# Edge counting of a graph kernel: per-group sums added on GpSimd, against sums kept in PSUM per tile

## The chip, the cores and the metric

One core of a Trainium2 chip. The metric is the device time of one execution in microseconds (us), the median of several runs. Engines are named as in the profile: PE is TensorE's matmul side, PEld its weight loads, DVE is VectorE, ACT is ScalarE, POOL is GpSimd, SP is SyncE, which issues most DMAs. A "q" after the name (DVEq, PEldq, SPq) marks what the engine's sequencer does: register arithmetic, loads of a register from memory, branches, DMA issues.

## The reference, cut to what matters

The model runs 1250 nodes with 512 features and 20000 edges through four layers: a SAGE layer, an attention and expert layer, a graph attention layer and a small MLP. The edges come sorted by their destination. Every graph layer sums over edges, as here:

```python
neigh_sum = jax.ops.segment_sum(x[edge_src], edge_dst, num_segments=n)
```

The kernel never gathers rows per edge. It counts, once, how many edges run from each source to each destination, in a 1250 x 1250 matrix `count`, and every later layer uses this matrix in matmuls or as a mask.

## The kernel before, in words

The program is a row of blocks, and each block ends in a barrier of all engines. `index_edges` (line 85) and `count_edges` (line 206) come first, then `sage` (line 391 on), attention, routing, experts, the graph attention and the last MLP.

**Tiles and groups.** The destinations are cut into T = 10 tiles of P = 125 nodes. The edges of one tile lie next to each other in the sorted list, some 2000 of them. They are cut into groups of 128 x CHUNKS edges, CHUNKS = 6, so 768 edges in a group, and a group into 6 chunks of 128 edges. The number of groups is fixed at GROUPS = 36 by the worst case (line 26); the groups that no tile needs read padding that matches no node. With the inputs here 30 groups hold edges.

**`index_edges`** loads the edge lists, writes them back to DRAM as floats with padding, and works out on DVE, in a chain of small linked operations (lines 175 to 203), for every group its tile (`group_tile`, `tile_base`) and where its edges begin (`group_offset`). POOL makes constants, among them `node_no` (0 to 1249 in each partition, int16, line 153), and clears the 125 x 11 x 1250 float matrix `keep.count` (line 158). SP issues the loads of x and of two weight matrices, and the writing of zeros to a 4.6 MB DRAM tensor (line 137).

**`count_edges`** makes for each chunk two one-hot matrices and multiplies them on PE: `hot_dst` (128 edges x 125 nodes of the tile) are the weights, `hot_src` (128 edges x 1250 nodes) moves in three pieces of 512, 512 and 226 columns (line 330). The sum over the 6 chunks of a group stays in PSUM.

- SP loads a group's edges into `ends[:, u]`, u being the group's number modulo 2, when DVE has done the group two before (lines 230 to 241). It first reads the offset into a register (`value_load`, line 231).
- DVE makes `near`, the destination minus the tile's first node (line 286), and `hot_src` with one comparison of `node_no` for each chunk (line 296). A ring of 12 slots in `hot_src` is handed back by PE through `hot_free`.
- ACT makes `hot_dst` as relu(1 - |node - near|): six activations of 125 columns (line 253) and one of 750 (line 256), and copies a group's sums out of PSUM into `moved` (line 263).
- POOL reads the group's tile into a register (line 313) and adds `moved` to that tile's rows of `count`, 125 x 1250 floats (line 317).
- PE starts a group when `hot_dst` is there, and a chunk when its `hot_src` is there (lines 324 to 340).

DVE is not made to wait for POOL by any semaphore. Two copies of `moved` and of the PSUM sums let the stages of two groups overlap.

Of the kernel before, what the change touches and what calls it, by code (L numbers as in the profile page):

```python
# [5 lines left out]
ALU = mybir.AluOpType  # L6
# [15 lines left out]
CHUNKS = 6  # L22
# [62 lines left out]
def index_edges(b, keep):  # L85
# [3 lines left out]
    with ExitStack() as ctx:  # L89
# [20 lines left out]
        offset = b.sb(ctx, "offset", [128, GROUPS])  # L110
        counts = b.ps(ctx, "counts", [128, T])
# [8 lines left out]
        with nc.Block() as block:  # L120
# [21 lines left out]
            def _(pool):  # L142
# [10 lines left out]
                pool.iota(keep.node_no[:], [[1, NODES]], base=0, channel_multiplier=0).then_inc(const_ok, 1)  # L153
# [4 lines left out]
                pool.memset(keep.count[:], 0.0).then_inc(ident_ok, 1)  # L158
# [9 lines left out]
            def _(v):  # L168
# [24 lines left out]
                link(v.tensor_scalar(keep.tile_base[:], tile_of[:], float(P), None, ALU.mult))  # L193
# [9 lines left out]
                link(v.tensor_copy(keep.group_tile[:], tile_of[0:1, :]))  # L203

def count_edges(b, keep):
# [3 lines left out]
    with ExitStack() as ctx:  # L210
        ends = b.sb(ctx, "edge_ends", [128, 2, 2, CHUNKS])
        near = b.sb(ctx, "near", [128, 2, CHUNKS])
        hot_src = b.sb(ctx, "hot_src", [128, RING, NODES], BF16)
        away = b.sb(ctx, "away", [128, CHUNKS, P])
        hot_dst = b.sb(ctx, "hot_dst", [128, 2, CHUNKS, P], BF16)
        sums = b.ps(ctx, "sums", [128, 2, 2048])
        ends_in = [b.sem(ctx, f"ends_in{u}") for u in range(2)]
        near_ok = b.sem(ctx, "near_ok")
        hot_ok = b.sem(ctx, "hot_ok")
        hot_free = b.sem(ctx, "hot_free")  # L220
        away_ok = b.sem(ctx, "away_ok")
        dst_ok = b.sem(ctx, "dst_ok")
        moved = b.sb(ctx, "moved", [P, 2, NODES])
        moved_ok = b.sem(ctx, "moved_ok")
        sums_added = b.sem(ctx, "sums_added")
        with nc.Block() as block:

            @block.sync
            def _(sp):
                def load(m, u):  # L230
                    at = sp.value_load(keep.group_offset[0:1, bass.ds(m, 1)], min_val=0, max_val=EDGES)
                    sp.dma_start(ends[:, u], keep.edges[:, bass.ds(at, GROUP)].rearrange("e (p c) -> p e c", p=128)
                                 ).then_inc(ends_in[u], 16)

                load(0, 0)
                load(1, 1)
                with sp.Fori(1, GROUPS // 2) as i:
                    for u in range(2):

                        sp.wait_ge(hot_ok, CHUNKS * (2 * i + u - 1))  # L240
                        load(2 * i + u, u)

                sp.wait_ge(keep.zeros_out, 16)

            @block.scalar
            def _(act):
                def hots(m, u):

                    act.wait_ge(near_ok, m + 1)

                    act.wait_ge(dst_ok, m)
                    for c in range(CHUNKS):
                        ins = act.activation(away[:, c], keep.node_no[:, 0:P], ACT.Abs, bias=near[:, u, c:c + 1], scale=-1.0)
                    ins.then_inc(away_ok, 1)
                    act.wait_ge(away_ok, m + 1)
                    act.activation(hot_dst[:, u], away[:], ACT.Relu, bias=keep.ones[:, 0:1], scale=-1.0).then_inc(dst_ok, 1)

                def move(m, u):

                    act.wait_ge(hot_free, RING + CHUNKS * (m + 1))  # L260

                    act.wait_ge(sums_added, m)
                    act.activation(moved[:, u], sums[0:P, u, 0:NODES], ACT.Copy).then_inc(moved_ok, 1)  # L263

                hots(0, 0)
                hots(1, 1)
                move(0, 0)
                with act.Fori(1, GROUPS // 2) as i:
                    for u in range(2):

                        act.wait_ge(hot_free, RING + CHUNKS * (2 * i + u - 1))
                        hots(2 * i + u, u)
                        move(2 * i + u - 1, 1 - u)
                move(GROUPS - 1, 1)

            @block.vector
            def _(v):
                v.sem_inc(hot_free, RING)

                def nears(m, u, k):  # L280

                    v.wait_ge(ends_in[u], 16 * k + 16)
                    if not isinstance(m, int) or m >= 2:

                        v.wait_ge(dst_ok, m - 1)
                    v.tensor_scalar(near[:, u], ends[:, u, 1], keep.tile_base[:, bass.ds(m, 1)], None,
                                    ALU.subtract).then_inc(near_ok, 1)

                def hots(m, u, k):

                    for c in range(CHUNKS):
                        if c == CHUNKS - 1 and not (isinstance(m, int) and m == GROUPS - 1):
                            nears(m + 1, 1 - u, k + u)

                        v.wait_ge(hot_free, CHUNKS * m + c + 1)
                        v.tensor_scalar(hot_src[:, CHUNKS * u + c], keep.node_no[:], ends[:, u, 0, c:c + 1], None,  # L296
                                        ALU.is_equal).then_inc(hot_ok, 1)

                nears(0, 0, 0)
                hots(0, 0, 0)  # L300
                with v.Fori(0, GROUPS // 2 - 1) as i:
                    hots(2 * i + 1, 1, i)
                    hots(2 * i + 2, 0, i + 1)
                hots(GROUPS - 1, 1, GROUPS // 2 - 1)

            @block.gpsimd
            def _(pool):
# [2024 lines left out]
```

## Time and profile before

| what | us |
|---|---|
| median of 3 runs (2274.53 to 2279.76) | 2277.01 |
| span of the profiled execution | 2277.8 |
| `index_edges`, to the barrier | 0 to 28 |
| waiting for the first edges | 28 to 49.9 |
| `count_edges`, DVE at work | 49.9 to 242 |
| last sums moved and added, barrier | to 251.9 |
| everything after | 251.9 to 2277.8 |

The profiled execution has no time of its own beside its span; the span lies 0.8 us above the median of the runs, and inside their spread. Over the whole span PE is busy 79%, DVE 49%, ACT 32%, POOL 16%. Such shares average over stages of quite different kinds. The counting stage is under a tenth of the span, so what the change is worth has to be read in the window from 28 to 252 us alone.

### The profile page before, as it was taken

What the parts mean: (1) busy time and instruction counts of PE and PEld (TensorE: products, weight loads), DVE (VectorE), ACT (ScalarE), POOL (GpSimd) and SP (SyncE); (2) the same over time, 40 slices, a digit from 0 to 9 for tenths busy, and PEclk for the clock granted to TensorE, in tenths of its full rate; (3) what the DMA queues carried; (4) which work ended last, traced back from release to release, by engine and by line L of the source; (5) the groups of instructions that cost most, each with busy time, mean ns of one, the idle gap of its engine ahead of it and who ended that gap; (6) DMA issues with size and microseconds to landing.
All of it is one profiled execution on the core that took longest, in us unless ns stands there. A gap on an engine that the chain in (4) does not pass through costs nothing. (4 is left out here: it accounts for less than half of the span.)

```text
span 2277.8 us, 23120 instructions
## 1 busy us (share of the span) xinstructions
PE 1790.6 (79%) x7199; PEld 952.6 (42%) x7200; DVE 1117.3 (49%) x1647; ACT 737.6 (32%) x1309; POOL 363.6 (16%) x193
## 2 busy tenths in 40 slices
PE   0777699789999999998499999999918004777778
PEld 0444444345656566664344444444413001222245
DVE  4999724714434343445211111111055696999951
ACT  1776403104434343431011111111101006787732
POOL 2555203300000000003200000000023003444420
PEclk9988899889999999999599999999958557999969
DMA  5000103210000000004355127420052202011010
GB/s 171 1 1 1 47 22 92 65 32 10 1 10 0 9 0 0 1 1 182 106 198 225 43 99 306 170 97 18 9 137 86 83 31 73 30 44 44 1 38 8
DMA packets 87569, 141.82 MB, mean 62 GB/s; under 512 B 37122, under 2 KB 45466, under 8 KB 83418
## 3 DMA queue, kind: packets, MB, share of 16 engines
q1 hardware_dynamic: 77994, 126.81, 16.2%
q10 hardware_dynamic: 5040, 9.18, 1.2%
q0 software_dynamic: 4480, 5.14, 1.0%
q8 instruction: 30, 0.49, 0.1%
q14 instruction: 25, 0.20, 0.0%
HBM read 117.10 MB, written 24.00 MB: 62 GB/s over the span
## 5 line engine op out<-in xcount | busy, mean ns | idle before, releaser
L1853 PE MATMUL gat_sums<-weight,w_now 125*65 125x512 f32 (+1 forms) x480 | 195.2, 547 | 87.1 <-ACT weight L1808 86.2
L1350 PE MATMUL up<-w,y 128*128 x544 | 240.5, 600 | 6.4 <-issue 4.6
L1373 PE MATMUL down<-w,o 128*128 x544 | 236.4, 592 | 3.2 <-ACT o L1411 3.2
L868 PE MATMUL scores<-k_t,q_t 128*125 128x512 f32 (+1 forms) x480 | 220.5, 548 | 4.3 <-ACT probs L926 4.3
L330 PE MATMUL sums<-hot_src,hot_dst 128*125 128x512 bf16 (+1 forms) x648 | 142.7, 379 | 95.6 <-DVE hot_src L296 69.3
L1411 ACT ACTIVATE o<-hid_turned,b_now 128x128 f32<-128x128 f32 x272 | 71.9, 415 | 414.6 <-PE hid_turned L1360 414.6
L1888 DVE SCALAR_TENSOR_TENSOR far<-shift_rows,minus_now,far 125x1250 f32<-125x1250 f32 x80 | 179.3, 2269 | 15.1 <-ACT far L1780 14.3
L1874 POOL TENSOR_TENSOR far<-far,worth 125x1250 f32<-125x1250 f32 x32 | 120.6, 3769 | 273.3 <-DVE far L1888 273.3
L296 DVE TENSOR_SCALAR hot_src<-node_no,edge_ends 128x1250 bf16<-128x1250 int16 x216 | 160.3, 809 | 0.3 <-PE sums L330 0.2
L810 PEld LDWEIGHTS turned<-ident,probs 125*125 125x125 f32 x800 | 118.0, 187 | 100.8 <-issue 61.1
L1350 PEld LDWEIGHTS up<-w,y 128*128 128x128 f32 x544 | 102.9, 192 | 134.2 <-issue 134.2
L914 ACT ACTIVATE probs_t<-turned 125x500 f32<-125x500 f32 (+1 forms) x160 | 77.3, 483 | 252.2 <-PE turned L810 252.1
L1449 DVE COPY y<-up 128x512 f32<-128x512 f32 x68 | 47.0, 691 | 223.4 <-PE up L1350 223.4
L1373 PEld LDWEIGHTS down<-w,o 128*128 128x128 f32 x544 | 102.0, 190 | 125.4 <-issue 125.4
L1853 PEld LDWEIGHTS gat_sums<-weight,w_now 125*65 125x65 f32 x480 | 63.5, 144 | 216.5 <-issue 127.2
L330 PEld LDWEIGHTS sums<-hot_src,hot_dst 128*125 128x125 bf16 x648 | 88.3, 152 | 149.7 <-DVE hot_src L296 55.0
L810 PE MATMUL turned<-ident,probs 125*125 125x125 f32 x800 | 131.7, 279 | 9.5 <-DVE probs_t L984 5.7
L830 PE MATMUL mixed<-probs_t,vals_now 125*64 125x125 f32 x1600 | 135.0, 284 | 0.4 <-DVE mixed_t L968 0.4
L1695 DVE CUSTOM_DVE_ANT_0 masked<-no_edge,src_halves 125x1250 bf16<-125x1250 bf16 x80 | 119.4, 1562 | 30.2 <-DMA src_halves<-halves_rows 30.2
L974 DVE TENSOR_REDUCE top<-scores 125x1 f32<-125x1250 f32 x80 | 116.1, 1451 | 21.8 <-PE scores L868 21.8
L317 POOL TENSOR_TENSOR count<-moved,count 125x1250 f32 x36 | 103.2, 2867 | 132.4 <-ACT moved L263 83.0
L984 DVE COPY probs_t<-turned 125x500 f32<-125x500 f32 x80 | 54.3, 679 | 139.3 <-PE turned L810 139.3
(297 smaller groups left out, 2312.5 us busy)
## 6 DMA issues: line engine op xcount, KB each, us to landing
w<-in_L_ffn_W SPq DMA_DIRECT2D x16, 4096.0 KB, 15.3
shift_rows<-shifts_rows SPq DMA_DIRECT2D x16, 610.4 KB
worth_rows<-worth_part SPq DMA_DIRECT2D x10, 610.4 KB
worth<-worth_rows SPq DMA_DIRECT2D x1, 6103.5 KB
src_halves<-halves_rows SPq DMA_DIRECT2D x8, 610.4 KB
slots_in<-zeros SPq DMA_DIRECT2D x1, 4608.0 KB, 26.9
y<-slots_in ACTq DMA_DIRECT2D x18, 256.0 KB, 2.8
slots_out<-y ACTq DMA_DIRECT2D x17, 256.0 KB, 2.1
```

The lines of the kernel that those rows point to most:

```text
L296: v.tensor_scalar(hot_src[:, CHUNKS * u + c], keep.node_no[:], ends[:, u, 0, c:c + 1], None, ALU.is_equal).then_inc(hot_ok, 1)
L330: ins = pe.matmul(sums[0:P, u, c0:c0 + w], hot_dst[:, u, c], hot_src[:, CHUNKS * u + c, c0:c0 + w], start=(c == 0), stop=(c == CHUNKS - 1))
L810: ins = pe.transpose(turned[0:P, P * s:P * s + P], probs[:, k % 2, P * (s0 + s):P * (s0 + s) + P], keep.ident[0:P, 0:P])
L830: ins = pe.matmul(mixed[rows, 0:P], vals_now[:, s, h], probs_t[:, (2 * t + h) % 4, s], start=(s == 0), stop=(s == T - 1), tile_position=(0 ...
L868: ins = pe.matmul(scores[0:P, h, c0:c0 + w], q_t[:, h, P * t:P * t + P], k_t[:, c0:c0 + w], start=True, stop=True)
L974: v.tensor_reduce(top[:, at], scores[0:P, k % 2, 0:NODES], AX.X, ALU.max).then_inc(max_ok, 1)
L1350: ins = pe.matmul(up[:, f % 2], rows_t[:, c], w[:, c, 512 * f:512 * f + 512], start=(c == 0), stop=(c == C - 1))
L1373: ins = pe.matmul(down[:], hid_t[:, f], w[:, f], start=(f == 0), stop=(f == FB - 1))
L1695: v.tensor_tensor_reduce(out=masked[:, n % 2], in0=keep.no_edge[:, t], in1=src[:, h % 2], scale=1.0, scalar=LOWEST, op0=ALU.add, op1=ALU.m ...
L1853: ins = pe.matmul(sums[0:WIDE, u, c0:c0 + w], w_now[:, u, s], weight[:, j % 2, c0:c0 + w], start=(s == 0), stop=(s == T - 1))
L1874: pool.tensor_tensor(to, to, keep.worth[:, j % T], ALU.add).then_inc(worthy_ok[1], 1)
L1888: v.scalar_tensor_tensor(to, rows[:, u, 0], minus_now[:, u, s, 0:1], to, ALU.add, ALU.min).then_inc(near_ok, 1)
```

## The change

- CHUNKS is 4, so a group is 512 edges; GROUPS becomes 50 by the same formula, and 50 x 4 = 200 chunks are made where 36 x 6 = 216 were. 41 groups hold edges with these inputs.
- The sums of a tile stay in PSUM over all its groups: two halves of three banks, tile t using half t mod 2. Both halves are cleared by ACT with a copy of zeros at the start; every matmul accumulates (`start=False`). When a tile's last chunk is done, ACT copies its sums to `count` and clears the half.
- POOL's additions, `moved` and the clearing of `count` are gone. POOL writes `nothing`, 125 x 1250 zeros.
- `hot_dst` is one DVE comparison per chunk of a slice of `node_no` (lengthened to 1375) that begins at 125 x tile, so `near` and the eight activations per group are gone.
- The loop over groups reads from memory into registers: on SP the offset and the number of clears to wait for, on DVE the tile, on PE the half.
- All groups' edges have a place of their own in SBUF. SP loads a group when the load two before has landed and the tile two before has been cleared.

The diff, without the extra SBUF declarations:

```diff
@@ -19,7 +19,7 @@
 C = D // 128
 EPS = 1e-5
 
-CHUNKS = 6
+CHUNKS = 4
 RING = 2 * CHUNKS
 GROUP = 128 * CHUNKS
 
...
@@ -150,12 +153,11 @@
                           allow_small_or_imprecise_dtypes=True).then_inc(const_ok, 1)
                 pool.iota(group_no[:], [[1, GROUPS]], base=0, channel_multiplier=0,
                           allow_small_or_imprecise_dtypes=True).then_inc(const_ok, 1)
-                pool.iota(keep.node_no[:], [[1, NODES]], base=0, channel_multiplier=0).then_inc(const_ok, 1)
+                pool.iota(keep.node_no[:], [[1, NODES + P]], base=0, channel_multiplier=0).then_inc(const_ok, 1)
                 pool.memset(keep.ident[:], 0.0).then_inc(ident_ok, 1)
                 pool.wait_ge(ident_ok, 1)
                 pool.affine_select(out=keep.ident[:], in_=keep.ident[:], compare_op=ALU.not_equal, fill=1.0,
                                    base=0, pattern=[[-1, 128]], channel_multiplier=1).then_inc(ident_ok, 1)
-                pool.memset(keep.count[:], 0.0).then_inc(ident_ok, 1)
 
             @block.tensor
             def _(pe):
@@ -190,7 +192,6 @@
                 link(v.tensor_tensor(past[:], group_no[:].unsqueeze(2).to_broadcast([128, GROUPS, T]),
                                      ends[:, 1:T + 1].unsqueeze(1).to_broadcast([128, GROUPS, T]), ALU.is_ge))
                 link(v.tensor_reduce(tile_of[:], past[:], AX.X, ALU.add))
-                link(v.tensor_scalar(keep.tile_base[:], tile_of[:], float(P), None, ALU.mult))
 
                 link(v.tensor_scalar(shift[:], past[:, :, 0], -1.0, 1.0, ALU.mult, ALU.add))
                 link(v.tensor_scalar(offset[:], shift[:], first[:, 0:1], None, ALU.mult))
@@ -201,6 +202,16 @@
                 link(v.tensor_scalar(offset[:], offset[:], float(EDGES), 0.0, ALU.min, ALU.max))
                 link(v.tensor_copy(keep.group_offset[:], offset[0:1, :]))
                 link(v.tensor_copy(keep.group_tile[:], tile_of[0:1, :]))
+                link(v.tensor_scalar(odd[:], tile_of[0:1, :], 1.0, None, ALU.add))
+                link(v.tensor_copy(keep.group_need[:], odd[:]))
+
+                link(v.tensor_reduce(odd[:], past[0:1, :, 0:T:2], AX.X, ALU.add))
+                link(v.tensor_reduce(even[:], past[0:1, :, 1:T:2], AX.X, ALU.add))
+                link(v.tensor_tensor(odd[:], odd[:], even[:], ALU.subtract))
+                link(v.tensor_copy(keep.group_half[:], odd[:]))
+
+                link(v.tensor_scalar(chunk_end[:], ends[0:1, 1:T + 1], float(CHUNKS), float(RING), ALU.mult, ALU.add))
+                link(v.tensor_copy(keep.chunk_end[:], chunk_end[:]))
 
 
 def count_edges(b, keep):
@@ -208,135 +219,93 @@
 
     nc = b.nc
     with ExitStack() as ctx:
-        ends = b.sb(ctx, "edge_ends", [128, 2, 2, CHUNKS])
-        near = b.sb(ctx, "near", [128, 2, CHUNKS])
+        ends = b.sb(ctx, "edge_ends", [128, GROUPS, 2, CHUNKS])
         hot_src = b.sb(ctx, "hot_src", [128, RING, NODES], BF16)
-        away = b.sb(ctx, "away", [128, CHUNKS, P])
-        hot_dst = b.sb(ctx, "hot_dst", [128, 2, CHUNKS, P], BF16)
-        sums = b.ps(ctx, "sums", [128, 2, 2048])
+        hot_dst = b.sb(ctx, "hot_dst", [128, RING, P], BF16)
+        nothing = b.sb(ctx, "nothing", [P, NODES])
+
+        sums = b.ps(ctx, "sums", [128, 2, 3 * 512])
         ends_in = [b.sem(ctx, f"ends_in{u}") for u in range(2)]
-        near_ok = b.sem(ctx, "near_ok")
+        nothing_ok = b.sem(ctx, "nothing_ok")
+        cleared = b.sem(ctx, "sums_cleared")
         hot_ok = b.sem(ctx, "hot_ok")
         hot_free = b.sem(ctx, "hot_free")
-        away_ok = b.sem(ctx, "away_ok")
-        dst_ok = b.sem(ctx, "dst_ok")
-        moved = b.sb(ctx, "moved", [P, 2, NODES])
         moved_ok = b.sem(ctx, "moved_ok")
-        sums_added = b.sem(ctx, "sums_added")
         with nc.Block() as block:
 
             @block.sync
             def _(sp):
-                def load(m, u):
-                    at = sp.value_load(keep.group_offset[0:1, bass.ds(m, 1)], min_val=0, max_val=EDGES)
-                    sp.dma_start(ends[:, u], keep.edges[:, bass.ds(at, GROUP)].rearrange("e (p c) -> p e c", p=128)
-                                 ).then_inc(ends_in[u], 16)
-
-                load(0, 0)
-                load(1, 1)
-                with sp.Fori(1, GROUPS // 2) as i:
+                for u in range(2):
+                    sp.sem_inc(ends_in[u], 16)
+                with sp.Fori(0, GROUPS // 2) as i:
                     for u in range(2):
-
-                        sp.wait_ge(hot_ok, CHUNKS * (2 * i + u - 1))
-                        load(2 * i + u, u)
+                        m = 2 * i + u
+
+                        sp.wait_ge(ends_in[u], 16 * i + 16)
+                        need = sp.value_load(keep.group_need[0:1, bass.ds(m, 1)], min_val=1, max_val=T + 1)
+                        at = sp.value_load(keep.group_offset[0:1, bass.ds(m, 1)], min_val=0, max_val=EDGES)
+                        sp.wait_ge(cleared, need)
+                        sp.dma_start(ends[:, bass.ds(m, 1)].rearrange("p a e c -> p (a e) c"),
+                                     keep.edges[:, bass.ds(at, GROUP)].rearrange("e (p c) -> p e c", p=128)).then_inc(ends_in[u], 16)
 
                 sp.wait_ge(keep.zeros_out, 16)
+
+            @block.gpsimd
+            def _(pool):
+                pool.memset(nothing[:], 0.0).then_inc(nothing_ok, 1)
 
             @block.scalar
             def _(act):
-                def hots(m, u):
-
-                    act.wait_ge(near_ok, m + 1)
-
-                    act.wait_ge(dst_ok, m)
-                    for c in range(CHUNKS):
-                        ins = act.activation(away[:, c], keep.node_no[:, 0:P], ACT.Abs, bias=near[:, u, c:c + 1], scale=-1.0)
-                    ins.then_inc(away_ok, 1)
-                    act.wait_ge(away_ok, m + 1)
-                    act.activation(hot_dst[:, u], away[:], ACT.Relu, bias=keep.ones[:, 0:1], scale=-1.0).then_inc(dst_ok, 1)
-
-                def move(m, u):
-
-                    act.wait_ge(hot_free, RING + CHUNKS * (m + 1))
-
-                    act.wait_ge(sums_added, m)
-                    act.activation(moved[:, u], sums[0:P, u, 0:NODES], ACT.Copy).then_inc(moved_ok, 1)
-
-                hots(0, 0)
-                hots(1, 1)
-                move(0, 0)
-                with act.Fori(1, GROUPS // 2) as i:
-                    for u in range(2):
-
-                        act.wait_ge(hot_free, RING + CHUNKS * (2 * i + u - 1))
-                        hots(2 * i + u, u)
-                        move(2 * i + u - 1, 1 - u)
-                move(GROUPS - 1, 1)
+                act.wait_ge(nothing_ok, 1)
+                for half in range(2):
+
+                    act.activation(sums[0:P, half, 0:NODES], nothing[:], ACT.Copy).then_inc(cleared, 1)
+                for t in range(T):
+                    done = act.value_load(keep.chunk_end[0:1, t:t + 1], min_val=RING, max_val=RING + CHUNKS * GROUPS)
+
+                    act.wait_ge(hot_free, done)
+                    act.wait_ge(cleared, t + 2)
+                    act.activation(keep.count[:, t], sums[0:P, t % 2, 0:NODES], ACT.Copy).then_inc(moved_ok, 1)
+                    act.wait_ge(moved_ok, t + 1)
+                    act.activation(sums[0:P, t % 2, 0:NODES], nothing[:], ACT.Copy).then_inc(cleared, 1)
 
             @block.vector
             def _(v):
                 v.sem_inc(hot_free, RING)
 
-                def nears(m, u, k):
-
-                    v.wait_ge(ends_in[u], 16 * k + 16)
-                    if not isinstance(m, int) or m >= 2:
-
-                        v.wait_ge(dst_ok, m - 1)
-                    v.tensor_scalar(near[:, u], ends[:, u, 1], keep.tile_base[:, bass.ds(m, 1)], None,
-                                    ALU.subtract).then_inc(near_ok, 1)
-
                 def hots(m, u, k):
 
+                    tile = v.value_load(keep.group_tile[0:1, bass.ds(m, 1)], min_val=0, max_val=T)
+                    v.wait_ge(ends_in[u], 16 * k + 32)
                     for c in range(CHUNKS):
-                        if c == CHUNKS - 1 and not (isinstance(m, int) and m == GROUPS - 1):
-                            nears(m + 1, 1 - u, k + u)
-
-                        v.wait_ge(hot_free, CHUNKS * m + c + 1)
-                        v.tensor_scalar(hot_src[:, CHUNKS * u + c], keep.node_no[:], ends[:, u, 0, c:c + 1], None,
+                        if c % 2 == 0:
+
+                            v.wait_ge(hot_free, CHUNKS * m + c + 2)
+                        at = ends[:, bass.ds(m, 1), :, c:c + 1].rearrange("p a e c -> p (a e c)")
+                        v.tensor_scalar(hot_dst[:, CHUNKS * u + c], keep.node_no[:, bass.ds(P * tile, P)], at[:, 1:2], None, ALU.is_equal)
+                        v.tensor_scalar(hot_src[:, CHUNKS * u + c], keep.node_no[:, 0:NODES], at[:, 0:1], None,
                                         ALU.is_equal).then_inc(hot_ok, 1)
 
-                nears(0, 0, 0)
-                hots(0, 0, 0)
-                with v.Fori(0, GROUPS // 2 - 1) as i:
-                    hots(2 * i + 1, 1, i)
-                    hots(2 * i + 2, 0, i + 1)
-                hots(GROUPS - 1, 1, GROUPS // 2 - 1)
-
-            @block.gpsimd
-            def _(pool):
-                pool.sem_inc(sums_added, 1)
-
-                def add(m, u):
-
-                    pool.wait_ge(moved_ok, m + 1)
-                    row = pool.value_load(keep.group_tile[0:1, bass.ds(m, 1)], min_val=0, max_val=T)
-
-                    pool.wait_ge(sums_added, m + 1)
-                    to = keep.count[:, bass.ds(row, 1), :].rearrange("p a n -> p (a n)")
-                    pool.tensor_tensor(to, moved[:, u], to, ALU.add).then_inc(sums_added, 1)
-
-                with pool.Fori(0, GROUPS // 2) as i:
+                with v.Fori(0, GROUPS // 2) as i:
                     for u in range(2):
-                        add(2 * i + u, u)
+                        hots(2 * i + u, u, i)
 
             @block.tensor
             def _(pe):
+                pe.wait_ge(cleared, 2)
+
                 def group(m, u):
-                    pe.wait_ge(dst_ok, m + 1)
+                    half = pe.value_load(keep.group_half[0:1, bass.ds(m, 1)], min_val=0, max_val=1)
+                    to = sums[0:P, bass.ds(half, 1)].rearrange("p a n -> p (a n)")
                     for c in range(CHUNKS):
                         pe.wait_ge(hot_ok, CHUNKS * m + c + 1)
                         for c0, w in COLS:
-                            ins = pe.matmul(sums[0:P, u, c0:c0 + w], hot_dst[:, u, c], hot_src[:, CHUNKS * u + c, c0:c0 + w],
-                                            start=(c == 0), stop=(c == CHUNKS - 1))
+                            ins = pe.matmul(to[:, c0:c0 + w], hot_dst[:, CHUNKS * u + c], hot_src[:, CHUNKS * u + c, c0:c0 + w],
+                                            start=False, stop=True, skip_group_check=True)
                         ins.then_inc(hot_free, 1)
 
-                group(0, 0)
-                group(1, 1)
-                with pe.Fori(1, GROUPS // 2) as i:
+                with pe.Fori(0, GROUPS // 2) as i:
                     for u in range(2):
-
-                        pe.wait_ge(moved_ok, 2 * i + u - 1)
                         group(2 * i + u, u)
...
-            keep.count = b.sb(stage, "count", [P, T + 1, NODES])
+            keep.count = b.sb(stage, "count", [P, T, NODES])
```

## Rows read from the trace of the kernel before

**Rows 1.** Busy time of every engine, 50 to 247 us, with granted clock and DMA.

```profile
core 0: us, PE busy (x) PEld busy (x) DVE busy (x) ACT busy (x) POOL busy (x), PEclk, DMA share, GB/s
...
50.00:247.00 197.00, 142.59 (x648) 88.34 (x648) 186.38 (x252) 136.90 (x287) 100.81 (x35) 0.90 0.02 1
```

**Rows 2.** Groups of instructions by line, 50 to 252 us.

```profile
L296 DVE TENSOR_SCALAR hot_src<-node_no,edge_ends 128x1250 bf16<-128x1250 int16 x216 | 160.3, 809 | 0.3 <-PE sums L330 0.2
L317 POOL TENSOR_TENSOR count<-moved,count 125x1250 f32 x36 | 103.2, 2867 | 132.4 <-ACT moved L263 83.0 <-issue 45.3 <-POOL count L317 4.2
L286 DVE TENSOR_SCALAR near<-edge_ends,tile_base 128x6 f32<-128x6 f32 x36 | 31.1, 863 | 33.2 <-DMA edge_ends<-edge_lists 33.2
```

**Rows 3.** Timeline, 225 to 262 us: start, length, engine, line, operation.

```profile
228.04 2.81 DVE L296 TENSOR_SCALAR hot_src<-node_no,edge_ends 128x1250 bf16<-128x1250 int16 x6
...
231.09 3.41 PE L330 MATMUL sums<-hot_src,hot_dst 128*125 128x512 bf16 x18 [1.72 <-ACT hot_dst L256]
231.23 0.23 DVE L286 TENSOR_SCALAR near<-edge_ends,tile_base 128x6 f32<-128x6 f32 x1 [0.38 <-DMA edge_ends<-edge_lists]
231.37 5.40 DVE L296 TENSOR_SCALAR hot_src<-node_no,edge_ends 128x1250 bf16<-128x1250 int16 x6
...
232.88 3.09 POOL L317 TENSOR_TENSOR count<-moved,count 125x1250 f32 x1 [5.24 <-ACT moved L263]
...
247.17 1.21 ACT L263 ACTIVATE moved<-sums 125x1250 f32<-125x1250 f32 x1 [4.15 <-PE sums L330]
249.20 2.39 POOL L317 TENSOR_TENSOR count<-moved,count 125x1250 f32 x1 [2.53 <-ACT moved L263]
251.90 0.35 SPq L444 DMA_DIRECT2D sage_rows<-in_L_gnn_bias  x1
```

**Rows 4.** Timeline, 0 to 60 us.

```profile
4.33 11.64 POOL L158 MEMSET count<- 125x13750 f32 x1
...
11.85 4.16 DVE L193 TENSOR_SCALAR tile_base<-tile_of 128x36 f32<-128x36 f32 x1
...
22.11 0.17 DVE L203 CAST group_tile<-tile_of 1x36 int32<-1x36 f32 x1
22.84 4.90 SPq L137 DMA_DIRECT2D slots_in<-zeros  x1
...
49.90 0.23 DVE L286 TENSOR_SCALAR near<-edge_ends,tile_base 128x6 f32<-128x6 f32 x1 [27.61 <-DMA edge_ends<-edge_lists]
...
53.93 0.42 PEld L330 LDWEIGHTS sums<-hot_src,hot_dst 128*125 128x125 bf16 x2 [0.20 <-DVE hot_src L296]
...
57.05 0.42 PEld L330 LDWEIGHTS sums<-hot_src,hot_dst 128*125 128x125 bf16 x2 [0.20 <-issue]
```

**Rows 5.** One line's instructions: L232, the loads of a group's edges (SP).

```profile
L232 SPq DMA_DIRECT2D edge_ends<-edge_lists x36: 378/382/11880, 29.2 to 232.7; - x36
...
DMA to landing us min/median/max: 1.7/1.7/20.7
```

**Rows 6.** One line's instructions: L1300, register loads of PE and DVE, 1195 to 1213 us.

```profile
L1300 PEldq TENSOR_LOAD <-slot_tables_i x3: 300/300/302, 1209.4 to 1211.0; - x3
...
L1300 PEldq SEQ_ASSERT  x3: 18/18/18, 1210.0 to 1211.5; - x3
```

**Rows 7.** One line's instructions: L1350, matmuls with an address from a register, 1212 to 1214 us.

```profile
L1350 PEldq FUSED_REGOPS  x8: 46/46/46, 1212.0 to 1212.9; - x8
```

**Rows 8.** One line's instructions: L328, PE's wait ahead of a chunk, 242 to 242.6 us.

```profile
L328 PEldq ALU_OP  x5: 32/32/32, 242.1 to 242.5; - x5
```

**Rows 9.** One line's instructions: L336, the end of PE's loop, 231.9 to 232.5 us.

```profile
L336 PEldq COMPARE_BRANCH  x1: 207/207/207, 232.1 to 232.1; - x1
```

**Rows 10.** Line L1300 again: one register load of DVE, 1195.7 to 1196.6 us.

```profile
L1300 DVEq FUSED_REGOPS  x2: 57/124/190, 1195.7 to 1196.2; - x2
```

**Rows 11.** One line's instructions: L295, DVE's wait ahead of L296, 231.2 to 231.9 us.

```profile
L295 DVEq ALU_OP  x5: 40/40/40, 231.3 to 231.8; - x5
```

**Rows 12.** One line's instructions: L286, the address and the subtraction for `near`.

```profile
L286 DVEq FUSED_REGOPS  x34: 57/60/64, 55.5 to 234.4; - x34
```

More of the change, by code:

```diff
@@ L110, in index_edges @@
         offset = b.sb(ctx, "offset", [128, GROUPS])
+        odd = b.sb(ctx, "odd", [1, GROUPS])
+        even = b.sb(ctx, "even", [1, GROUPS])
+        chunk_end = b.sb(ctx, "chunk_end_f", [1, T])
         counts = b.ps(ctx, "counts", [128, T])
@@ L2247, in program @@
         keep.minus_half = b.sb(ctx, "minus_half", [128, T])
-        keep.node_no = b.sb(ctx, "node_no", [128, NODES], I16)
-        keep.tile_base = b.sb(ctx, "tile_base", [128, GROUPS])
+        keep.node_no = b.sb(ctx, "node_no", [128, NODES + P], I16)
+        keep.group_need = b.sb(ctx, "group_need", [1, GROUPS], I32)
+        keep.group_half = b.sb(ctx, "group_half", [1, GROUPS], I32)
+        keep.chunk_end = b.sb(ctx, "chunk_end", [1, T], I32)
         keep.group_offset = b.sb(ctx, "group_offset", [1, GROUPS], I32)
```

## The prediction

> **What bounds the kernel now.** I read the busy times by window first, then the groups by line, then the timeline. In the window of the counting stage DVE is busy 186 of 197 us, and no other engine is above 143, so DVE is the bound there [rows 1]. But the groups show that this is not all work: the mean comparison for `hot_src` is 809 ns, and a `near` of six columns has a mean of 863 ns [rows 2]. In the timeline, six comparisons without company take 2.81 us: less the last one's own length of some 0.53, they start 0.456 us apart, and a `near` delays the next by 0.14 us. The next six take 5.40 us, and in their middle lies one POOL addition, 232.88 to 235.97, across which DVE does not go on [rows 3]. So the needed DVE time is 216 x 0.456 + 36 x 0.14 = 103.5 us; of the 186 us busy, 83 us are DVE held up, 2.3 us for each of the 36 additions of 2.87 us [rows 2]. There is no semaphore from POOL to DVE, so I take this as the two engines excluding each other. The stage ends with PE's last matmul at 247.2, a move of 1.2 us, an addition of 2.4 us and the barrier at 251.9 [rows 3].
>
> **The change part by part.**
>
> Index stage. It ends with SP, which issues the big write of zeros until 27.7 us, while DVE is done at 22.3 [rows 4]. Dropping POOL's clearing of 11.6 us frees DVE's one held operation, 4.2 us instead of some 0.2; seven more small linked operations of about 0.2 us and the longer lists give back some 2 us. All of it lies under SP: nothing gained; if that cover were gone, 2 us would be.
>
> First edges. They land at 49.9 us because their load queues behind the zeros: 20.7 us to landing, where the median load has 1.7 [rows 4, 5]. ACT's clearing of the two halves, at 1.2 us each after POOL's fill of about 1.1 (the 11.6 us fill has eleven times as many elements), delays the first issue from 29.2 to about 31. The issue itself then blocks up to 11.9 us [rows 5], so it still lands at about 49.9. Nothing; uncovered, 2 us.
>
> DVE's datapath. POOL's hold is gone. A chunk is one `hot_src`, 0.456 us, and one `hot_dst`, 125 columns of the same kind. The slope between 6 and 1250 columns is (0.456 - 0.14)/1244 = 0.25 ns a column, so `hot_dst` costs 0.14 + 0.03 = 0.17 us. That gives 0.626 us a chunk, 2.5 us a group, 125 us for 200 chunks.
>
> PE's array. The 18 matmuls of a group in a warm stretch took 3.41 us [rows 3]; without the last one's tail of some 0.2, that is 0.535 us a chunk, 2.14 us a group of four. Below DVE.
>
> PE's sequencer. This is new. Each group begins with a register load: three of them follow each other at 0.75 us, of which the load proper is 0.30 [rows 6]. Each matmul now has an output address from a register; matmuls with one issue 0.13 us apart (eight from 1212.0 to 1212.9) [rows 7], where a whole chunk of three with fixed addresses issues in about 0.11 [rows 8]. So a chunk costs 3 x 0.125 + 0.05 for its wait = 0.43 us and four cost 1.72. The loop's end, with a branch of 0.21 us, costs some 0.5 per two groups [rows 9]. Sum: 0.75 + 1.72 + 0.25 = 2.72 us a group, more than the array needs and more than DVE's datapath needs. Bounds: 0.75 + 0.45 + 0.25 = 1.45, if the address were worked out once a group; 3.2, if the register work of a matmul were 0.17 us, as two pieces would make it.
>
> DVE's sequencer. A register load takes 0.7 us from its first step to its last [rows 10]. Wait and issue of one instruction cost 0.11 us [rows 11], and register work for an address 0.06 more, plus a gap [rows 12]. `hot_dst` has two such addresses, so 0.16 to 0.2 us; `hot_src` 0.13. A group costs 4 x 0.33 + 0.7 + 0.4 for loop and wait = 2.4, between 2.3 and 2.6. It runs ahead of the datapath, and PE is still longer.
>
> SP. Two register loads of about 0.6 us and a DMA issue of 0.38, with waits, make some 2.2 us a group, below 2.72. At a change of tile the gate matters: tile t+2 is loaded only when tile t is copied (1.2 us) and cleared (1.2 us), then 0.4 us of issue and 1.7 us of landing [rows 5], about 5 us after PE's last chunk of tile t. The ring lets DVE be at most 8 of tile t+1's 16 chunks ahead of PE by then, so at least 8 chunks, 5 us, remain. Just hidden. Late next would be the first load of a tile.
>
> The groups without edges (9 of 50) cost the same as others and are in the sum.
>
> End. The last tile is copied out under the empty groups, so the 4.4 us of move and addition after PE go; the barrier stays some 0.3 us.
>
> **Sum.** PE begins at about 50.7. 50 x 2.72 = 136 us, then 0.6 us of the last matmuls and 0.3 us of barrier: 187.6, against 251.9 [rows 3]. That is 64 us less. The profiled span is 2277.8 and the runs' median 2277.0, so I take 64 from the median: 2213.
>
> - *Slower sequencers or comparisons.* Register loads of 0.6 us instead of 0.3 make 3.02 us a group, 151 us, and 2228. Instead, `hot_dst` could run at one column a cycle, four times the slope, because odd tiles begin at an address that is no multiple of four bytes: 0.14 + 0.125 = 0.27 us, 2.9 us a group, 145 us, and 2222. Both bounds of PE's register work together with small stalls reach 3.25 us and 2240. Chance 0.2. The alignment is asked for by the Trainium skill, "VectorE: DVE Perf Modes", section on "Mode 2×_1P"; no row of before has an unaligned slice.
> - *The gate shows.* If each of some eight changes of tile leaves PE dry for the 5 us of copy, clear and load, 40 us come back: 2253. Against it: the 8 chunks of cover. Chance 0.04.
> - *The change does not do what it says.* If DVE is held by something else than POOL, a chunk stays at 0.81 + 0.17 = 0.98 us: 196 us from 49.9, so 247, and 2272. Against it: the long operations lie just where the additions lie. Chance 0.02.
> - *Slower than before.* PE's clock. At the start, weight loads show one chunk per 1.04 us (53.93 to 57.05 is three chunks) [rows 4], twice the 0.535 above, so the engine runs at the lower of its two levels, 1.2 GHz, after its long idleness. If the pauses for register loads held it there all through, 200 x 1.04 = 208 us from 50.7, 259.4 at the barrier: 7.5 us slower, 2284.5. It decides once more than 95% of the stage is at that level. Against it: granted clock 0.90 in a stage with pauses of 2 us [rows 1], and a PE at 1.04 us a chunk would have no pauses. Chance 0.03.
>
> **How the numbers follow.** My forecast, PE's sequencer at 2.72, has 0.46. Its own range, 2206 to 2222, covers 2.6 to 2.9 us a group. The range reaches down to DVE's bound with a `hot_dst` at the 0.14 us of a `near` (0.6 us a chunk, 119 us: 2196) and up to the slower sequencers, 2240. It leaves out the gate, the failed change and the clock, 0.09, and a few hundredths at its ends. A measurement here can tell about 0.2%, 4.6 us, from no change. Faster by more than that: all but the clock and half of the failed change, 0.95. Within it 0.02, slower 0.03.
>
> **What would show it.** Right, if the changed profile has no `hot_src` above 0.6 us, POOL idle in the stage, DVE's `near` replaced by 200 short comparisons 0.17 us before their `hot_src`, the first edges still landing near 50 us, and the barrier near 188. The step on PE's sequencer is right if PE's weight loads show pauses of half a microsecond once a group with idleness put down to issue, and DVE idle with PE as releaser; it is wrong if DVE is busy throughout and PE waits for `hot_src`. The gate shows as DVE waiting for the DMA of edges at changes of tile. If `hot_src` still has lengths of 2 to 3 us, the reading of the hold is wrong. If the barrier is earlier but the total is not, a later stage gave the time back.

## The result and the profile after

The changed kernel takes 2198.59 us, median of 4 runs (2197.06 to 2202.79), against 2277.03 before: a ratio of 0.9665, 95% interval 0.9649 to 0.9681. It is faster by 78 us; 64 were forecast, and 2198.6 lies inside the range of 2196 to 2240. The profiled span is 2200.6, 77.2 below that of before.

Where the time went is read from three stretches of the changed kernel: to the first edges, the counting stage, and the rest (columns: stretch, length, busy time and instructions of PE, PEld, DVE, ACT and POOL, granted clock, DMA share, GB/s).

```profile
0.00:50.70 50.70, 0.60 (x2) 0.51 (x3) 15.05 (x47) 3.63 (x3) 4.57 (x15) 1.00 0.61 191
50.70:175.60 124.90, 114.14 (x600) 76.46 (x600) 123.66 (x400) 24.30 (x20) 0.00 (x0) 1.00 0.06 2
175.60:2200.60 2025.00, 1644.98 (x6549) 862.00 (x6549) 914.34 (x1355) 598.81 (x1020) 245.01 (x141) 0.91 0.19 65
```

The stage from the first edges to the barrier was 202 us (49.9 to 251.9) and is 124.9. The rest was 2025.9 and is 2025.0. So the gain is made in the stage, nothing of it is given back later, and DVE is now busy 123.7 of 124.9 us. These are the groups of instructions of the changed kernel, 28 to 180 us, to be held against [rows 2]:

```profile
L303 PE MATMUL sums<-hot_src,hot_dst 128*125 128x512 bf16 (+1 forms) x600 | 114.1, 347 | 52.4 <-DVE hot_src L286 52.3
L286 DVE TENSOR_SCALAR hot_src<-node_no,edge_ends 128x1250 bf16<-128x1250 int16 x200 | 106.6, 533 | 0.0
...
L285 DVE TENSOR_SCALAR hot_dst<-node_no,edge_ends 128x125 bf16 x200 | 48.3, 242 | 29.6 <-DMA edge_ends<-edge_lists 29.5
L270 ACT ACTIVATE sums<-nothing 125x1250 f32<-125x1250 f32 x10 | 12.2, 1217 | 0.3
L268 ACT ACTIVATE count<-sums 125x1250 f32<-125x1250 f32 x10 | 12.1, 1213 | 99.1 <-PE sums L303 99.1
```

The mean `hot_src` is 533 ns where it was 809, and DVE waits for edges only once, for the first. So the gate (a load that must wait until the tile two before is cleared) never shows at a change of tile. The timeline gives the pace, here at the start and at the end:

```profile
50.70 0.26 DVE L285 TENSOR_SCALAR hot_dst<-node_no,edge_ends 128x125 bf16 x1 [29.50 <-DMA edge_ends<-edge_lists]
50.88 0.54 DVE L286 TENSOR_SCALAR hot_src<-node_no,edge_ends 128x1250 bf16<-128x1250 int16 x1
51.33 0.25 DVE L285 TENSOR_SCALAR hot_dst<-node_no,edge_ends 128x125 bf16 x1
...
165.95 4.48 PE L303 MATMUL sums<-hot_src,hot_dst 128*125 128x512 bf16 x24 [0.45 <-DVE hot_src L286]
...
170.90 4.48 PE L303 MATMUL sums<-hot_src,hot_dst 128*125 128x512 bf16 x24 [0.47 <-DVE hot_src L286]
...
173.91 0.53 DVE L286 TENSOR_SCALAR hot_src<-node_no,edge_ends 128x1250 bf16<-128x1250 int16 x1
175.65 0.35 SPq L413 DMA_DIRECT2D sage_rows<-in_L_gnn_bias  x1
```

From 50.88 to 173.91 are 199 chunks: 0.618 us each, of which 0.162 are `hot_dst` and 0.456 `hot_src`. There are no pauses between them at any change of group or tile. PE makes two groups in 4.48 us and then waits 0.45 for DVE.

### The profile page after: what moved, and what is told of

It is laid out like the page before. It is cut to its first block and busy times, and to the rows that moved or that the text cites. A ratio compares the mean times of both kernels' runs of the same rounds, so it can differ in the third digit from the quotient of the medians.

```text
span 2200.6 us, 23590 instructions
## 1 busy us (share of the span) xinstructions
PE 1759.7 (80%) x7151; PEld 939.0 (43%) x7152; DVE 1053.0 (48%) x1802; ACT 626.7 (28%) x1043; POOL 249.6 (11%) x156
## 5 line engine op out<-in xcount | busy, mean ns | idle before, releaser
L303 PE MATMUL sums<-hot_src,hot_dst 128*125 128x512 bf16 (+1 forms) x600 | 114.1, 347 | 52.4 <-DVE hot_src L286 52.3
L1664 DVE CUSTOM_DVE_ANT_0 masked<-no_edge,src_halves 125x1250 bf16<-125x1250 bf16 x80 | 119.4, 1569 | 30.4 <-DMA src_halves<-halves_rows 30.4
L1430 DVE TENSOR_TENSOR y<-down,o 128x512 f32<-128x512 f32 x17 | 11.8, 691 | 220.1 <-PE down L1342 220.1
L1777 ACT ACTIVATE weight<-far 125x1250 f32<-125x1250 f32 x80 | 99.4, 1242 | 55.0 <-DVE far L1870 52.2
L303 PEld LDWEIGHTS sums<-hot_src,hot_dst 128*125 128x125 bf16 x600 | 76.5, 138 | 89.8 <-issue 61.2
```

The lines of the kernel that those rows point to most:

```text
L303: ins = pe.matmul(to[:, c0:c0 + w], hot_dst[:, CHUNKS * u + c], hot_src[:, CHUNKS * u + c, c0:c0 + w], start=False, stop=True, skip_group_ ...
L1664: v.tensor_tensor_reduce(out=masked[:, n % 2], in0=keep.no_edge[:, t], in1=src[:, h % 2], scale=1.0, scalar=LOWEST, op0=ALU.add, op1=ALU.m ...
L1777: act.activation(weight[:, j % 2], far[:, j % RING], ACT.Exp, scale=-1.0).then_inc(weight_ok, 1)
```

## The experiments

Sizes are read from each run's own profile, as the time at which the next block's first load is issued (the barrier) and the time of the first comparison. E7 to e9 have medians of four runs as well. The kernel before was timed anew beside them: its medians were 2281.91 beside e7 and e8 and 2289.77 beside e9, and the ratios below are to these. The part behind the barrier takes 2021 to 2026 us in every run, so the barrier shows what an edit does.

| run | first `hot_src` | barrier | span |
|---|---|---|---|
| before | 50.04 | 251.90 | 2277.8 |
| after | 50.88 | 175.65 | 2200.6 |
| e1 | 50.05 | 192.90 | 2219.3 |
| e2 | 61.94 | 312.46 | 2334.3 |
| e3 | 50.88 | 253.72 | 2279.4 |
| e4 | 50.96 | 205.42 | 2227.5 |
| e5 | 50.77 | 242.06 | 2267.0 |
| e6 | 51.27 | 208.01 | 2232.5 |
| e7 | 35.38 | 160.69 | 2182.7 |
| e8 | 51.34 | 156.81 | 2178.0 |
| e9 | 36.36 | 142.16 | 2165.2 |
| e10 | 51.03 | 179.59 | 2203.2 |
| e11 | 51.01 | 185.38 | 2207.6 |

Two theories stood against each other. The first is the prediction's: POOL's additions and DVE's comparisons exclude each other, and without them DVE's own work is what is left. The rival: the gain comes from what was done once a group (moves, waits, `near`), whatever POOL does.

**e1: the kernel before, without the addition.**

```diff
-                    to = keep.count[:, bass.ds(row, 1), :].rearrange("p a n -> p (a n)")
-                    pool.tensor_tensor(to, moved[:, u], to, ALU.add).then_inc(sums_added, 1)
+                    pool.sem_inc(sums_added, 1)
```

> The kernel before, with POOL's 36 additions left out (the counts stay zero, so the layers after work on an empty matrix). If the additions hold DVE up, the 83 us of hold go, and the next bound shows: ACT, whose activations take some 3.9 us a group, 36 x 3.9 = 140 us from 49.9, barrier near 193 instead of 251.9, about 2218 us. If POOL does not matter to DVE, only the last addition behind PE goes: 2272 to 2275 us, and comparisons of 2 to 3 us stay.

The counts stay at zero in this kernel. The barrier fell to 192.9, the span to 2219.3. The groups of this run, 28 to 312 us:

```profile
L296 DVE TENSOR_SCALAR hot_src<-node_no,edge_ends 128x1250 bf16<-128x1250 int16 x216 | 114.5, 547 | 0.1
...
L253 ACT ACTIVATE away<-node_no,near 128x125 f32<-128x125 int16 x216 | 66.1, 387 | 21.1 <-DVE near L286 21.0
L263 ACT ACTIVATE moved<-sums 125x1250 f32<-125x1250 f32 x36 | 43.0, 1194 | 4.7 <-PE sums L329 4.7
L256 ACT ACTIVATE hot_dst<-away,ones 128x750 bf16<-128x750 f32 x36 | 33.1, 920 | 1.2
```

All long comparisons are gone (the longest is 0.552 us), and ACT is the next bound. From the first edges to the barrier it is busy 135.6 of 143.0 us, DVE 119.4 (columns as in the stretches above):

```profile
49.90:192.90 143.00, 124.19 (x648) 79.54 (x648) 119.38 (x252) 135.61 (x288) 0.00 (x0) 1.00 0.03 2
```

Dropping the additions alone is worth 59 of the 76 us by which the barrier moved; the other 17 needed ACT relieved as well.

**e2: the kernel before, with groups of 4 chunks and nothing else.**

```diff
-CHUNKS = 6
+CHUNKS = 4
```

> The kernel before with groups of 4 chunks and nothing else. If each addition costs DVE 2.3 us: 50 x 2.3 + 200 x 0.456 + 50 x 0.14 = 213 us busy where 186 are now, some 26 us slower, about 2303 us. If the number of chunks is what counts: 16 chunks fewer, 7 us faster, about 2270 us.

Slower, as the first theory had it, but by more. Some 12 us lie ahead of the stage, and they show the hold once more. A cast on DVE, which took 0.37 us in the kernel before, began just behind POOL's clearing of `count` and ended with it:

```profile
4.13 11.64 POOL L158 MEMSET count<- 125x13750 f32 x1
4.19 11.67 DVE L171 CAST src_f<-src_i 125x160 f32<-125x160 int32 x1
```

So the loads behind the cast in SP's queue left late, the first large one at 17.3 us instead of 5.9. In the kernel before the cast had begun at 4.11 us, ahead of the clearing (4.33 [rows 4]). With smaller groups POOL's fill of `pad` takes 0.52 us instead of 0.73, and the clearing begins 0.20 us sooner; one execution does not show how often the two meet in this order. The changed kernel has no clearing of `count` any more.

The stage itself took 250.7 us instead of 202.0. Its groups, and then its busy times from the first edges to the barrier:

```profile
L296 DVE TENSOR_SCALAR hot_src<-node_no,edge_ends 128x1250 bf16<-128x1250 int16 x200 | 180.2, 961 | 0.0
...
L317 POOL TENSOR_TENSOR count<-moved,count 125x1250 f32 x50 | 138.4, 2769 | 157.9 <-ACT moved L263 96.6 <-issue 55.2 <-POOL count L317 6.2
...
L286 DVE TENSOR_SCALAR near<-edge_ends,tile_base 128x4 f32<-128x4 f32 x50 | 39.9, 798 | 59.8 <-DMA edge_ends<-edge_lists 59.8
```

```profile
61.80:312.40 250.60, 164.70 (x600) 92.10 (x600) 213.44 (x250) 155.72 (x300) 138.44 (x50) 0.80 0.03 1
```

DVE is busy 213.4 us, and 213 were expected: each of 50 additions cost the 2.3 us that the 36 cost before. (The two groups add up to 220 because neighbouring operations overlap.) What was missed is the wait for edges: 59.8 us with the first one's 31.1, so 28.7 in the stage, where before had 33.2 - 27.6 = 5.6 [rows 2, 4]. A group's load began only when the group two before was compared, and with smaller groups that is too late. So the finer groups are a loss by themselves; they paid only because the additions went and the loads no longer wait for DVE.

**e3 and e4: the changed kernel with POOL given work that nobody waits for.** E3 adds 36 additions, e4 has fills in their place (and a register load ahead of each).

```diff
+                with pool.Fori(0, 18) as i:
+                    for u in range(2):
+                        pool.wait_ge(hot_ok, CHUNKS * (2 * i + u) + 1)
+                        pool.wait_ge(extra_ok, 2 * i + u + 1)
+                        pool.tensor_tensor(extra[:, 0], extra[:, 1], extra[:, 0], ALU.add).then_inc(extra_ok, 1)
```

> The changed kernel with 36 additions of 125 x 1250 floats on POOL, on data of their own, one behind the first chunk of each of the first 36 groups; nobody waits for them. If POOL and DVE exclude each other: 36 x 2.3 = 83 us more, about 2282 us, with comparisons of 2 to 3 us. If the gain came from the dropped waits and moves: 2199 us as without them.

> As with the additions, but 36 fills of 125 x 1250 floats with zero, which write and read nothing; a fill alone took 1.14 us. If a POOL operation that only writes holds DVE too (in the kernel before one 36-column DVE operation of 4.2 us ended with POOL's long fill): up to 36 x 1 = 36 us more, 2220 to 2235 us. If only operations that read hold it: 2199 us.

The additions put the barrier back by 78.1 us, to 253.72: the whole gain was gone, though not one wait or move of the old kernel had returned. That is 2.17 us for each addition. The timeline of e3 shows the hold on an operation of 125 columns that takes 0.24 us by itself:

```profile
149.08 2.74 POOL L263 TENSOR_TENSOR extra<-extra 125x1250 f32<-125x1250 f32 x1 [1.90 <-DVE hot_src L294]
...
149.46 2.42 DVE L293 TENSOR_SCALAR hot_dst<-node_no,edge_ends 128x125 bf16 x1
151.79 0.53 DVE L294 TENSOR_SCALAR hot_src<-node_no,edge_ends 128x1250 bf16<-128x1250 int16 x1
```

The comparison ends at 151.88, when the addition has ended at 151.82. The fills, which read nothing, hold DVE too, 29.8 us for 36; DVE's timeline in e4 beside the fill of 101.74 to 103.29:

```profile
102.14 1.20 DVE L294 TENSOR_SCALAR hot_dst<-node_no,edge_ends 128x125 bf16 x1
102.30 1.37 DVE L295 TENSOR_SCALAR hot_src<-node_no,edge_ends 128x1250 bf16<-128x1250 int16 x1
103.59 0.24 DVE L294 TENSOR_SCALAR hot_dst<-node_no,edge_ends 128x125 bf16 x1
```

Both operations had begun when the fill held them, so both lengths grow, but the time is lost once: the chunk takes 1.45 us (102.14 to 103.59) instead of 0.62, which is 0.83 us a fill. This falls in with the Trainium skill, "SBUF — State Buffer", section "Who interferes with whom": VectorE and GpSimd share a pair of ports, VectorE's two-port modes need it, and whoever issues first keeps it for its whole instruction. The trace agrees: the held comparison of e3 ends 0.06 us after the addition, and a fill, which begins while a comparison runs, takes 1.55 us here and took 1.14 alone. That the comparisons run in such a mode is not shown here by anything else.

**e5, e10: more register loads on PE, three and one per group; e6: `hot_dst` made twice.** The edit of e10; e5 has the added line three times:

```diff
                     half = pe.value_load(keep.group_half[0:1, bass.ds(m, 1)], min_val=0, max_val=1)
+                    pe.value_load(keep.group_tile[0:1, bass.ds(m, 1)], min_val=0, max_val=T)
```

> The changed kernel with three more register loads at the start of each group on PE. Theory: PE's sequencer needs 0.75 + 3 x 0.125 + 0.05 + 3 x 0.11 + 0.25 = 1.76 us a group and hides under DVE's 2.47; with 2.25 us more it needs 4.0 and becomes the bound: 50 x 4.0 = 200 us, some 76 us more, about 2275 us. If the sequencer works fully behind the matmuls in the queue, nothing changes: 2199 us.

> The changed kernel with one more register load per group on PE. By the sum 1.76 + 0.75 = 2.51 us a group on PE's sequencer against 2.47 on DVE's datapath: the two meet, so 0 to 5 us more, 2199 to 2204 us. By the sum of the prediction (register work at each matmul, 2.72 + 0.75 = 3.47): 50 us more, about 2249 us.

With one more, the barrier moved by 3.9 us; with three more, by 66.4. PE's timeline of e10 shows two groups in each line:

```profile
164.52 4.66 PE L304 MATMUL sums<-hot_src,hot_dst 128*125 128x512 bf16 x24 [0.41 <-DVE hot_src L286]
169.52 4.70 PE L304 MATMUL sums<-hot_src,hot_dst 128*125 128x512 bf16 x24 [0.34 <-DVE hot_src L286]
174.60 4.71 PE L304 MATMUL sums<-hot_src,hot_dst 128*125 128x512 bf16 x24 [0.38 <-DVE hot_src L286]
```

5.04 us for two groups, 2.52 each; in e5 the groups begin 3.6 to 4.0 us apart, and DVE waits for PE 51 us in all:

```profile
DVE hot_dst L285 <- PE sums L306: 51.1, 42, 1.6
DVE hot_dst L285 <- DMA edge_ends<-edge_lists: 35.7, 5, 29.4
```

So PE's sequencer needs about 2.5 us a group with one more load and 3.8 with three more, 0.65 us a load where 0.75 was expected; without them, by these numbers, it is under 2, well below DVE's 2.47.

The edit of e6:

```diff
+                        v.tensor_scalar(again[:, CHUNKS * u + c], keep.node_no[:, bass.ds(P * tile, P)], at[:, 1:2], None, ALU.is_equal)
```

> The changed kernel with each hot_dst comparison made twice, the second into a buffer that nobody reads. If DVE's datapath sets the pace: 200 x 0.162 = 32 us more, about 2231 us. If PE's sequencer does, as the prediction had it: no change until DVE passes it, 2199 to 2210 us.

32.4 us later at the barrier, 200 x 0.162. DVE's datapath sets the pace.

**e11: the changed kernel with groups of 6.**

```diff
-CHUNKS = 4
+CHUNKS = 6
```

> The changed kernel with groups of 6 chunks as before the change: 36 groups, 216 chunks. If only the number of chunks counts: 16 x 0.618 = 9.9 us more, about 2209 us. If what is done once a group counts: 14 groups fewer, faster than 2199 us.

9.7 us later at the barrier: 16 chunks at 0.618 make 9.9. What the changed kernel does once a group costs nothing; with e1 and e3, where additions alone took the gain away or brought most of it, the second theory has no ground left. Small groups are worth making here only for the padding that they save.

**e7: the first edges sooner.**

```diff
-                sp.dma_start(keep.x, a["x"].rearrange("(t p) d -> p t d", p=P)).then_inc(keep.x_in, 16)
...
+            @block.scalar
+            def _(act):
+                act.dma_start(keep.x, a["x"].rearrange("(t p) d -> p t d", p=P)).then_inc(keep.x_in, 16)
...
-                sp.wait_ge(keep.zeros_out, 16)
+                sp.dma_start(keep.slots_in.rearrange("(s p) d -> p s d", p=SLOT),
+                             keep.zeros[:].unsqueeze(1).to_broadcast([128, SLOTS + 1, D])).then_inc(keep.zeros_out, 16)
```

> The changed kernel with x and the two weight matrices loaded through ACT's queue and the writing of zeros issued by SP behind its last group, its wait at the end of the next block. If the first edges land at 50 us only because their load stands behind these in SP's queue: landing near 28 to 32 us, 18 to 22 us less, about 2179 us. If the DMA engines are simply full: landing near 40 us, about 2188 us. If something else holds the first group: 2199 us.

2184.98 us, ratio to before 0.9573 (0.9541 to 0.9604). The first edges land 15.5 us sooner, and the barrier is 15.0 earlier:

```profile
35.21 0.26 DVE L285 TENSOR_SCALAR hot_dst<-node_no,edge_ends 128x125 bf16 x1 [9.59 <-DMA edge_ends<-edge_lists]
```

This lies between the two expectations: the first load, issued at 28.8, still takes 6 us beside the weights that are on their way. The edit takes the zeros out of SP's queue and off the DMA engines at once, so the two causes weren't told apart.

**e8: only the groups that hold edges.**

```diff
+                link(v.tensor_reduce(odd[:, 0:1], past[0:1, 0:GROUPS:2, T - 1], AX.X, ALU.add))
+                link(v.tensor_scalar(odd[:, 0:1], odd[:, 0:1], -1.0, float(GROUPS // 2), ALU.mult, ALU.add))
+                link(v.tensor_copy(keep.pairs[:], odd[:, 0:1]))
...
-                with v.Fori(0, GROUPS // 2) as i:
+                pairs = v.value_load(keep.pairs[0:1, 0:1], min_val=T // 2, max_val=GROUPS // 2)
+                with v.Fori(0, pairs) as i:
```

and the same for SP's and PE's loops.

> The changed kernel with the loops over groups ended at the last pair that holds edges, the number read into a register: 42 groups instead of 50. If an empty group costs as much as another: 8 x 2.47 = 19.8 us less, a microsecond back for the number and the last tile's copy, which then shows at the end (1.2 us): about 2181 us. If empty groups are hidden: 2199 us.

2178.91 us, ratio 0.9540 (0.9511 to 0.9570). 168 chunks instead of 200; the barrier is 18.8 us earlier: 32 chunks at 0.618 make 19.8, less 0.5 us of a later start and 0.4 because the clearing behind the last tile's copy (to 156.55) now ends the stage.

**e9: both.** The edits of e7 and e8 together.

> Both rearrangements together on the changed kernel: x, weights and zeros out of the way of the first edges (15.5 us of 78 earlier start, measured alone as a span of 2182.7), and the loops ended at the last used pair (22.6 us, measured alone as a span of 2178.0). The two act at different ends of the stage, so their gains should add: 2200.6 - 17.9 - 22.6 = 2160 us of span. If the zeros, now written right behind the loop, get in the way of the next block's loads of its three rows or of its first writes: up to 12 us of that back, 2172 us.

2167.43 us, ratio 0.9468 (0.9452 to 0.9484), the fastest of all. The barrier is 33.5 us earlier than in the changed kernel, 15.0 + 18.8 = 33.8; the gains add. Behind it two of the next block's three row loads take 1.2 us to issue, where they took 0.3, beside the zeros:

```profile
142.16 0.35 SPq L419 DMA_DIRECT2D sage_rows<-in_L_gnn_bias  x1
...
142.55 1.18 SPq L419 DMA_DIRECT2D sage_rows<-in_L_gnn_gamma  x1
```

The part behind the barrier is 2023.0 us, against 2022.0 and 2021.2 in e7 and e8. The span is 5 us above the expectation, which had added gains of spans whose later parts vary by some 4 us.

## Why the prediction was right in its range, and which step failed

The reading of the hold was right; the bound that was forecast in its place was not. The time, 2198.59, lies outside the forecast's own range (2206 to 2222). It lies inside the wider one because that was drawn down to DVE's bound, the first rival, which had a chance of 0.25 and gave 2201. DVE busy throughout and PE waiting for `hot_src` is the sign that the prediction named for its step on PE's sequencer being wrong.

- **The hold.** Right. 83 us of DVE's 186 were read as hold. The 36 additions put back into the changed kernel cost 78, and leaving them out of the kernel before freed 59, until ACT was the bound.
- **DVE's datapath.** 0.626 us a chunk was worked out, 0.618 measured; `hot_dst` 0.17 and 0.162. The measured pace gives 200 x 0.618 = 123.6 us; the stage is 124.9 with PE's last chunk and the barrier.
- **PE's sequencer: the step that failed.** The sum had register work at every matmul, 3 x 0.125 us a chunk, since each matmul of the row read had some. It made 2.72 us a group, the largest of the terms, and so the forecast of 2213 instead of the first rival's 2201. In the changed kernel, one line's instructions show how often it happens:

```profile
L303 PEldq FUSED_REGOPS  x150: 46/46/46, 51.5 to 173.1; - x150
```

150 for 600 matmuls: three a group, for the three addresses of its first chunk, which the following three chunks use again (in the group of 170.0 us they begin at 170.8 to 171.0, ahead of the second chunk's wait at 171.2). In the row read from before [rows 7], each of the 16 matmuls of a loop step read another place of the weights, so each needed its own. With the forecast's own rows the sum is then 0.75 + (3 x 0.125 + 0.05) + 3 x 0.11 + 0.25 = 1.76 us, below DVE's 2.47. E10 and e5 bear this out: a slack of some 0.7 us, used up by one more register load. The prediction's lower bound, 1.45 with the address worked out once a group, came near this case.
- **The rival with a page.** A register load has a floor of about 600 ns by the Trainium skill, "DMA: Bandwidth & Descriptors", section "Latency and other measured facts". Here PE's 50 loads of `group_half` have a median of 0.302 us, as read from before, so the trace disagrees. That is the load proper; a whole register load, with the register work around it, cost PE 0.65 us in e5.

```profile
L298 PEldq TENSOR_LOAD <-group_half x50: 296/302/513, 32.6 to 172.1; - x50
```

- **Alignment.** The slices of odd tiles begin at addresses that are no multiple of four bytes. The `hot_dst` comparisons take 0.233 to 0.259 us whatever the tile, so the requirement in the Trainium skill, "VectorE: DVE Perf Modes", section on "Mode 2×_1P", did not decide here. The Trainium skill, "Vector Engine (DVE) Microarchitecture Reference", section 5.1, states that 4-byte alignment makes no difference; the trace agrees with that one.

```profile
L285 DVE TENSOR_SCALAR hot_dst<-node_no,edge_ends x200: 233/240/259, 50.7 to 173.8; 128x125 bf16 x100
```

- **The gate, the index stage, the first edges.** The gate never showed. The index chain on DVE ended at 21.2 us instead of 22.3 and stayed hidden. The first edges came 0.8 us later than before, 50.7, where none was forecast.
- **PE's clock.** PE makes two groups in 4.48 us from 165.95 on, 0.56 us a chunk where the rival on PE's clock had 1.04, so that rival did not come. The granted clock of the record is 1.00 in the whole stage.
- **The rest.** The later part was forecast as unchanged and is 0.9 us shorter, which is less than it varies over the runs (2021 to 2026). The next block's first 32 transposes took 5.67 us and now take 3.68, behind a PE that had worked up to the barrier; that this reaches the time is not shown.

The terms of the whole, from before to after at the barrier: hold -82.9 (DVE's 186.4 busy less the 103.5 needed), 16 chunks -7.3, `near` -5, waits for edges -5.6, `hot_dst` on DVE +32.4, the tail behind the last comparison -8.4 (from 9.6 to 1.2), start +0.8: -76.0 of -76.25 measured.

## What to carry to other kernels

When an engine is "busy" throughout, compare the mean of a group with its shortest members: a comparison of 0.53 us with a mean of 0.81 is a wait in disguise, and the timeline of the neighbouring engine names it. GpSimd work that no semaphore ties to VectorE can still cost it nearly its whole length (here 2.17 us for an addition of 2.4), so moving sums to PSUM was worth more than its own savings, and it could afford 32 us of new work on VectorE. Cost a sequencer by the number of different addresses in the loop body (here 150 register steps for 600 matmuls), not by the number of instructions that have one.

## What was not expected of the hardware

- A fill of 125 x 1250 floats on GpSimd, which reads nothing, also holds VectorE's comparisons, 0.83 us each, and is itself lengthened: 1.55 us beside VectorE, 1.14 alone. A fill of 11.6 us held a cast of 0.37 us for its whole length (e2).
- At the start of the stage before, from 53 to 58 us, PE's 512-column matmuls took 0.63 us (0.38 later on), while the granted clock of the record was 1.00 in this stretch. From 242.3 to 245.7 us they took up to 0.63 us as well, at a granted clock of 0.51, so 0.63 is the length at the lower level, 1.2 GHz. In these traces the lengths of the matmuls tell the level where the record of the clock does not.
